# Second batch's first two LN1 product chunks in a hand-written order of column and tile

## The chip, the cores and the metric

One NeuronCore of a Trainium2 chip runs the whole kernel. The metric is the device time of one execution in microseconds (us). A lower number is better.

## What is computed

The reference has two residual stages over x of shape (2 batches, 1024 rows, 2048 columns):

```python
x = x + tanh(g_xattn) * (fake_quant(layernorm(x)) @ fake_quant(ctx))     # ctx: (2, 2048, 2048)
x = x + tanh(g_ffn) * scale * (weighted(layernorm(x)) @ ffn_kernel)      # ffn_kernel: 2048 x 2048, 0 or 1
```

`fake_quant` rounds to 256 levels and back; `weighted` multiplies the last 20% of the columns by -4. "LN1" below is the first layer norm with its rounding, the left operand of the first product.

## The kernel before

**Tiles.** Each batch has 8 tiles of 128 rows (`MT`, index m), and the 2048 columns of the output are 4 chunks of 512 (`NC`, index c). A chunk of ctx, made of 8 granules of 256 rows, lies centered in one of two slots of `A2`. Chunks are numbered C = 4b + c, so the second batch (b = 1) has chunks 4 to 7, its granules are 32 to 63, and chunk C uses slot C % 2.

**A product of stage one** (`product1`, line 902) multiplies tile m of the rounded LN1 (`A1T`) with chunk c: 16 matmuls of 128x512 into one of four PSUM banks `Y`. It takes bank y % 4, where y = `g1(b, c, m)` is the product's place in the order. It waits until the last two transposed quarters of its tile have landed (line 914), until the granules of its chunk are there, and until `y_taken` says that the product four places earlier was taken from its bank (line 917).

**Taking.** VectorE's `take1` (line 1218) adds a finished product to X (line 1225). `groups` (line 1253) takes the products of a chunk tile by tile. In chunks 1 to 3 of a batch each tile first gets `pre` (line 1202, instruction at line 1215), which adds a rank-one correction and the column sums of ctx to X; `scale_corr` (line 1196) scales those sums after TensorE's `column_sums(C)` (line 926) has put them in the `corr` banks. VectorE executes the list written in its block, one entry after another, and an entry with a wait holds all that are behind it.

**The second batch's start.** Stage two of the first batch ends with plain products (`product2`). Beside them the second batch's LN1 tiles are made, one after another: statistics on VectorE (`stats1`), a scale from GpSimd (`rstd1`), rounding in quarters on VectorE (`u_round`, line 1131), centering on ScalarE (`u_center`, line 751), and a transposing DMA from SyncE's queue (`turn_a1`, line 391). The last two tiles, m = 6 (L = 14) and m = 7 (L = 15), are made after that, while TensorE is already in the second batch. On VectorE the takes of the first products stand between the parts of this work (lines 1601 to 1609), and the takes of m = 3 to 7 stand behind `row_beta` of tile 7 (line 1608).

**Order of products before.** All eight tiles of chunk 4, then all eight of chunk 5, and so on. `column_sums(C)` stands behind the first product of each chunk from 5 on, so those of chunk 5 are behind the ninth product.

**Chunk 6.** ScalarE's `quantized(6)` (line 865) scales granules with `ctx_scale` (line 701) and centers them into `A2` with `ctx_center` (line 706). Chunk 6 goes into the slot of chunk 4, so `a2_free(6)` (line 709) first waits until TensorE has finished the product of chunk 4 with tile 7, by its place in the order:

```python
def a2_users_done(C):
    b, c = divmod(C, NC)
    return g1(b, c, MT - 1) + 1
```

VectorE adds up the granules of chunk 6 in `acc` (`ctx_sum`, line 1175, instruction at line 1180), each after ScalarE has centered it. These sums stand beside chunk 5's takes: `beside_chunk(6)` (line 1265) clears `acc` at m = 0, adds granules 48 and 49 at m = 1, and one granule at each m from 2 to 7. Beside m = 1, 3, 5 and 7 there is also one of VectorE's steps of `pack_t` (line 1354), in which the ffn matrix is combined for the later stage (lines 1369, 1371, 1373, 1375). Within a tile the order on VectorE is: what stands beside it, `pre` of the next tile, `take1`.

**After it.** Chunks 6 and 7 and then the second batch's second stage (`product_s`, line 1000) follow on TensorE.

Of the kernel before, what the change touches and what calls it, by code (L numbers as in the profile page):

```python
# [6 lines left out]
def gated_quant_ffn_kernel(nc, x, ctx_in, scalars, kw, out):  # L7
# [23 lines left out]
    MT = S // P  # L31
    KT = K // P
    W = 512
    NC = D // W
# [14 lines left out]
    PLAIN = 2 * EARLY  # L49
# [9 lines left out]
    with st:  # L59
# [99 lines left out]
        def pc(i):  # L159
# [72 lines left out]
                  6: [((12, q),) for q in range(NC)], 7: [((13, q),) for q in range(NC)]}  # L232
        first_groups = [(0, 0), (0, 1), (0, 2), (1, 2), (1, 0), (1, 1), (0, 3), (0, 4), (1, 3), (0, 5), (1, 4), (0, 6),
                        (0, 7), (1, 5), (1, 6), (1, 7)]
        PE_TURNS = 3
        flipped = corr[:, 2:4, :].rearrange("p c n -> p (c n)").bitcast(BF16).rearrange("p (t q) -> p t q", q=P)
        ident = a1[:, 0, 0:P]

        def g1(b, c, m):

            if b == 0 and c < 2:
                return first_groups.index((c, m))
            return b * (2 * MT - PLAIN) * NC + c * MT + m

        def g2(b, m, q):

# [114 lines left out]
        def _(sp):  # L361
# [21 lines left out]
            def turn_tile(L):  # L383

                sp.wait_ge(a1_ready, units(L) + 1)
                sp.dma_start_transpose(A1T[:, :, L, :], aw[L % 2]).then_inc(a1_turned[L % 2], 16)
# [18 lines left out]
            for name in ("x0 g0 g1 g2 g3 x1 g4 g5 g6 g7 x2 g8 g9 x3 g10 g11 x4 g12 g13 g14 g15 x5 x6 x7").split():  # L405
                (load_x if name[0] == "x" else load_ctx)(int(name[1:]))
            for L in range(PE_TURNS, MT):
                turn_tile(L)
# [490 lines left out]
        def _(pe):  # L899
            pe.wait_ge(const_ready, CONSTS)  # L900

            def product1(b, c, m, first=0, end=KT):
                C, y, L = b * NC + c, g1(b, c, m), b * MT + m


                granular = m == 0 or (b == 0 and c < 2 and end - first < KT)
                if first == 0:
                    if not granular:
                        pe.wait_ge(*a2(NG * (C + 1)))
                    if b == 0:  # L910
                        pe.wait_ge(a1_turned[m % 2], a1_turns(m) + 16)
                    else:
                        for q in (NC - 2, NC - 1):
                            pe.wait_ge(a1_turned[q % 2], a1_turns(L, q) + 16)
                    if y >= 4:

                        pe.wait_ge(y_taken, y - 3)
                for t in range(first, end):
                    if granular and t % GK == 0:
                        pe.wait_ge(*a2(NG * C + t // GK + 1))  # L920
                    last = nc.tensor.matmul(Y[y % 4][:, :], A1T[:, t, m, :], A2[:, C % 2, t, :],  # L921
                                            start=(t == 0), stop=(t == KT - 1))
                if end == KT:
                    last.then_inc(y_ready, 1)

            def column_sums(C):

                if C >= NC:

                    pe.wait_ge(pre_ready, PRES[0])  # L930
                if C:
                    pe.wait_ge(*summed_up(C))
                else:
                    pe.wait_ge(*a2(NG * (C + 1)))
                parts = GK if C else KT
                for t in range(parts):
                    src = acc[:, t, :] if C else A2[:, C % 2, t, :]
                    last = nc.tensor.matmul(corr[:, C % NC, :], ones[:, :], src,  # L938
                                            start=(t == 0), stop=(t == parts - 1))
                last.then_inc(corr_raw, 1)  # L940
# [59 lines left out]
            def product_s(i, k, j):  # L1000

                n = i * NOP + k
                bank = bank_of(i, k, j)
                made = T_WEIGHTS[phase(i)]
                rhs = (KW[:, 0:KH, 0:H], KW[:, KH:KT, 0:H], made["T2"], made["T1"], made["T3"], KW[:, KH:KT, H:D],
                       made["T4"])[k]
                r = 2 * (n - EARLY * NOP * phase(i)) + j
                if r < 4:
                    pe.wait_ge(y_taken, g1(phase(i), NC - 1, 4 + r) + 1)
                elif r < 8:  # L1010
                    pe.wait_ge(pre_ready, sum(PRES[:phase(i) + 1]))
                else:
                    i0, k0 = divmod(n - 4, NOP)
                    if k0 == 0:
                        pe.wait_ge(s_copied, 2 * i0 + j + 1)
                    else:
                        pe.wait_ge(s_taken, after_take(i0, ("X11", "U2", "X22a", "U3", "X12", "X21")[k0 - 1], j))
                if leads(i) and k in (2, 3, 4, 6):
                    pe.wait_ge(t_ready, ({2: 4, 3: 8, 4: 12, 6: 16}, {2: 28, 3: 20, 4: 24, 6: 32})[phase(i)][k])
                if n == 0 and j == 0:  # L1020
                    for half_in in kw_in:
                        pe.wait_ge(half_in, 16)
                pe.wait_ge(s_turned[hl_of(n)], hl_turns(n))
                moved = ring[slot_of(n)].rearrange("p (h t c) -> p h t c", h=2, c=P)
                for t in range(HU):
                    for h in range(2):
                        last = nc.tensor.matmul(bank, moved[:, h, t], rhs[:, t, j * W:(j + 1) * W],  # L1027
                                                start=(t == 0 and h == 0), stop=(t == HU - 1 and h == 1))
                last.then_inc(s_ready, 1)

            for b in range(B):
                for c in range(2 if b == 0 else 0, NC):
                    for m in range(MT):
                        product1(b, c, m)
                        if m == 0 and b * NC + c > NC:
                            column_sums(b * NC + c)
                        if b == 0 and (c, m) in ((2, 3), (3, 0)):
                            column_sums(c)

                if b == 0:  # L1040
                    for i in range(EARLY):
                        for k in range(NOP):
                            for j in range(2):
                                product_s(i, k, j)
                    for m in range(PLAIN, MT):
                        for q in range(NC):
                            product2(m, q)
                            if m == 6 and q == 1:
                                column_sums(NC)
# [8 lines left out]
        def _(dve):  # L1058
# [143 lines left out]
            def pre(b, c, m):  # L1202


                first, end = PRE_SPANS[b][c]
                dve.wait_ge(corr_ready, b * NC + end)
                dve.wait_ge(beta_ready, b * MT + m + 1)
                if b == 0 and c < NC - 1:
                    dve.wait_ge(y_taken, max(g1(b, i, m) for i in range(first, end)) + 1)
                elif first < c:  # L1210

                    dve.wait_ge(y_taken, g1(b, c - 1, m) + 1)
                xs = X[:, m, first * W:end * W]
                cs = corr[:, first:end, :].rearrange("p c n -> p (c n)")
                nc.vector.scalar_tensor_tensor(xs, xs, beta[:, m:m + 1], cs, ALU.add, ALU.add)\  # L1215
                    .then_inc(pre_ready, 1)

            def take1(b, c, m):

                y = g1(b, c, m)  # L1220
                if c in PRE_SPANS[b] and (b or c == NC - 1):
                    dve.wait_ge(pre_ready, b * PRES[0] + MT * sorted(PRE_SPANS[b]).index(c) + m + 1)
                dve.wait_ge(y_ready, y + 1)
                xs = X[:, m, c * W:(c + 1) * W]
                nc.vector.scalar_tensor_tensor(xs, Y[y % 4][:, :], pc(AL), xs, ALU.mult, ALU.add)\  # L1225
                    .then_inc(y_taken, 1)
# [26 lines left out]
            def groups(b, c, ms, beside=lambda m: None):  # L1253


                ms = list(ms)
                if c in PRE_SPANS[b]:
                    pre(b, c, ms[0])
                for m, after in zip(ms, ms[1:] + [None]):
                    beside(m)  # L1260
                    if after is not None and c in PRE_SPANS[b]:
                        pre(b, c, after)
                    take1(b, c, m)
# [342 lines left out]
            for q in range(NC):  # L1606
                u_round(2 * MT - 1, q, 1, MT - 1)
            row_beta(2 * MT - 1, MT - 1, 1)
            groups(1, 0, range(3, MT))
            scale_corr(NC)  # L1610
            scale_corr(NC + 1)

            def beside_packing(C, steps):
                sums = beside_chunk(C)

                def beside(m):
                    sums(m)
                    if m in steps:
                        pack_t(1, steps[m])
                return beside  # L1620

            groups(1, 1, range(MT), beside_packing(6, {1: 0, 3: 1, 5: 2, 7: 3}))
            scale_corr(NC + 2)
            groups(1, 2, range(MT), beside_packing(7, {1: 4}))

# [77 lines left out]
```

## Time and profile before

| | |
|---|---|
| device time, median of 3 runs | 670.61 us (669.28 to 672.05) |
| time of the profiled execution | 669.4 us |
| its span, first to last instruction | 667.7 us |
| TensorE busy | 643.8 us, 96% of the span |
| VectorE busy | 483.8 us, 72% |
| ScalarE busy | 284.7 us, 43% |
| GpSimd busy | 188.4 us, 28% |
| mean granted TensorE clock | 0.997 |

The profiled execution's own time is 1.7 us more than its span and 1.2 us less than the median. In the rows further down PE is TensorE, DVE is VectorE, ACT is ScalarE, POOL is GpSimd and SPq is SyncE's queue. A timeline line gives the start, the length, the engine, the source line, the operation with output and inputs, the number of instructions merged, and in brackets the idle time before it with what ended it. Ends of matmuls are modelled, so the distance from one start to the next tells more than the length.

### The profile page before, as it was taken

Reading aid. Unit: us, or ns where it says so; the run is one execution under the profiler, and the core shown is the slowest. Engines: PE = TensorE matmul, PEld = TensorE weight load, DVE = VectorE, ACT = ScalarE, POOL = GpSimd, SP = SyncE. Lnnn points to the kernel's source line nnn. Section 1 sums busy time; section 2 is a strip of 40 time slices with the busy share of each in tenths; the row PEclk is TensorE's granted clock in tenths of the full one; section 3 lists DMA queues with packets and bytes.
Section 4 is the critical chain, followed back from the end, with each engine's and each line's share of the span. In section 5 each row is a group of like instructions: output and inputs, shape, how many; then the busy total and the mean of one; then the engine's idle time right before and its main releaser. Section 6 shows DMA issues by size and latency. Waiting matters only on the chain. (4 is left out here: it accounts for less than half of the span.)

```text
span 667.7 us, 8431 instructions
## 1 busy us (share of the span) xinstructions
PE 643.8 (96%) x3078; PEld 295.3 (44%) x3078; DVE 483.8 (72%) x726; ACT 284.7 (43%) x293; POOL 188.4 (28%) x251
## 2 busy tenths in 40 slices
PE   3979989999999999999999999999999999999997
PEld 3534434444444444444444444444444444444443
DVE  4996499997987986577625569959888998655131
ACT  4765464184923145547645183646661311111000
POOL 1377586422324340111101000002241624123121
PEclk9989999999999999999999999999999999999999
DMA  8999972035177979798996364001556677736103
GB/s 304 401 340 254 280 245 97 1 60 98 32 140 191 274 204 266 193 217 198 310 208 157 59 233 127 1 1 31 98 95 124 159 170 121 184 63 169 53 0 127
DMA packets 156634, 104.90 MB, mean 157 GB/s; under 512 B 133808, under 2 KB 133808, under 8 KB 152624
## 3 DMA queue, kind: packets, MB, share of 16 engines
q1 hardware_dynamic: 156448, 104.35, 60.9%
q8 instruction: 25, 0.41, 0.3%
q14 instruction: 17, 0.14, 0.1%
q10 hardware_dynamic: 144, 0.00, 0.0%
HBM read 54.53 MB, written 16.78 MB: 107 GB/s over the span
## 5 line engine op out<-in xcount | busy, mean ns | idle before, releaser
L921 PE MATMUL Y<-A,A1T 128*128 128x512 bf16 x1024 | 225.6, 381 | 7.6 <-issue 2.9
L921 PEld LDWEIGHTS Y<-A,A1T 128*128 128x128 bf16 x1024 | 99.5, 98 | 131.5 <-issue 9.3
L957 PE MATMUL Y<-KW,XT 128*128 128x512 fp8e4 x512 | 111.0, 380 | 0.1
L620 POOL TENSOR_TENSOR X<-X,A 128x512 f32<-128x512 f32 x48 | 70.2, 1482 | 134.7 <-DVE A L1443 73.6
L1100 DVE BATCH_NORM_STATS2 bn<-X 128x6 f32<-128x512 f32 x128 | 78.9, 679 | 4.3 <-issue 4.1
L957 PEld LDWEIGHTS Y<-KW,XT 128*128 128x128 f16 x512 | 50.0, 98 | 60.8 <-issue 0.6
L1225 DVE SCALAR_TENSOR_TENSOR X<-Y,par,X 128x512 f32<-128x512 f32 x64 | 46.8, 745 | 18.4 <-PE Y L921 18.4
L701 ACT ACTIVATE cq<-stage,par 128x1024 uint8<-128x1024 f32 x44 | 52.6, 1228 | 17.6 <-DVE A L1165 11.0
L1027 PE MATMUL Y<-KW,XT 128*128 128x512 fp8e4 x256 | 56.1, 379 | 0.4 <-DMA XT<-hl 0.4
L576 POOL TENSOR_TENSOR w<-mv,par 128x1 f32<-128x1 f32 x16 | 5.0, 310 | 169.1 <-DVE mv L1104 169.1
L706 ACT ACTIVATE A<-cq,par 128x1024 bf16<-128x1024 uint8 x40 | 43.9, 1139 | 17.8 <-PE Y L921 17.2
L751 ACT ACTIVATE a<-uq,par 128x512 bf16<-128x512 uint8 x32 | 22.9, 716 | 64.9 <-DVE uq L1131 41.9
L1215 DVE SCALAR_TENSOR_TENSOR X<-X,beta,corr 128x512 f32<-128x512 f32 (+1 forms) x48 | 43.4, 916 | 0.7
L610 POOL TENSOR_TENSOR acc<-acc,A 128x1024 f16<-128x1024 f16 x18 | 43.0, 2389 | 2.6
L1027 PE MATMUL corr<-KW,XT 128*128 128x512 fp8e4 x192 | 42.1, 379 | 0.0
L1437 DVE SCALAR_TENSOR_TENSOR X<-corr,par,X 128x512 f32<-128x512 f32 x30 | 21.1, 741 | 26.5 <-PE corr L1027 26.3
L561 POOL TENSOR_TENSOR w<-mv,par 128x1 f32<-128x1 f32 x16 | 3.6, 222 | 124.9 <-DVE mv L1104 124.8
L1027 PEld LDWEIGHTS Y<-KW,XT 128*128 128x128 f16 x256 | 24.9, 98 | 30.9 <-DVE X L1225 0.9
L1027 PE MATMUL Y<-KW,A1T 128*128 128x512 fp8e4 x160 | 35.4, 380 | 0.0
L1437 DVE SCALAR_TENSOR_TENSOR X<-Y,par,X 128x512 f32<-128x512 f32 x30 | 21.4, 742 | 17.6 <-PE Y L1027 14.2
L1027 PEld LDWEIGHTS corr<-KW,XT 128*128 128x128 f16 x192 | 18.8, 98 | 22.6
L1027 PE MATMUL Y<-A1T 128*128 128x512 fp8e4 x128 | 28.3, 380 | 0.0
(128 smaller groups left out, 799.8 us busy)
## 6 DMA issues: line engine op xcount, KB each, us to landing
stage<-in_ctx SPq DMA_DIRECT2D x48, 512.0 KB, 6.0
X<-in_x SPq DMA_DIRECT2D x16, 1024.0 KB, 7.8
out<-X SPq DMA_DIRECT2D x15, 1024.0 KB, 5.0
KW<-in_ctx SPq DMA_DIRECT2D x16, 512.0 KB, 9.3
KW<-in_L_ffn_kernel SPq DMA_DIRECT2D x2, 2048.0 KB, 10.4
A1T<-a SPq DMA_TRANSPOSE x32, 4.9
out<-X SPq DMA_DIRECT2D x1, 512.0 KB, 2.6
out<-X SPq DMA_DIRECT2D x2, 256.0 KB, 2.5
```

Source lines behind the costliest of these rows:

```text
L610: gt(acc[:, :, :], granule(0) if j == 1 else acc[:, :, :], granule(j), ALU.add).then_inc(acc_pool, 1)
L620: gt(xs, xs, u_temp[:, j], ALU.add).then_inc(s_added, 1)
L701: nc.scalar.activation(cq(g, s), src, ACT.Relu, bias=pc(Z2), scale=pc(R2)).then_inc(c_scaled, 1)
L706: nc.scalar.activation(A2[:, slot, bass.ds(j * GK, GK), :], cq(g, s), ACT.Identity, bias=pc(N2)).then_inc(a2_ready, 1)
L751: nc.scalar.activation(a1[:, q % 2], uq[:, q % 2], ACT.Identity, bias=pc(N1), accum_out=rs1[:, p, q:q + 1]).then_inc(a1_ready, 1)
L921: last = nc.tensor.matmul(Y[y % 4][:, :], A1T[:, t, m, :], A2[:, C % 2, t, :], start=(t == 0), stop=(t == KT - 1))
L957: last = nc.tensor.matmul(Y[q % 4][:, :], XT[:, m % 2, t // UK, h, t % UK, :], KW[:, t, q * W:(q + 1) * W], start=(t == 0 and h == 0), sto ...
L1027: last = nc.tensor.matmul(bank, moved[:, h, t], rhs[:, t, j * W:(j + 1) * W], start=(t == 0 and h == 0), stop=(t == HU - 1 and h == 1))
L1100: last = nc.vector.bn_stats(bn[:, k, q], src[:, q * W:(q + 1) * W])
L1215: nc.vector.scalar_tensor_tensor(xs, xs, beta[:, m:m + 1], cs, ALU.add, ALU.add)\
L1225: nc.vector.scalar_tensor_tensor(xs, Y[y % 4][:, :], pc(AL), xs, ALU.mult, ALU.add)\
L1437: nc.vector.scalar_tensor_tensor(xs, bank_of(i, k, j), pc(AF), xs, ALU.mult, ALU.add)\
```

## The change

In the second batch TensorE multiplies chunks 4 and 5 in the order of a new list `second_groups` of (c, m): six tiles of c = 0, two tiles of c = 1, and then in turns (0, 6), (1, 2), (0, 7), (1, 3), before the rest of c = 1. `g1` gives each of these products its place in that list. `column_sums(5)` stays behind the product (1, 0), which is now the seventh. VectorE takes six tiles of c = 0 before it scales the two chunks' column sums, and then follows the list; what stood beside a tile of c = 1 (`pre`, the sums of chunk 6, the packing) stands ahead of that tile's take, with `pre` of the same tile first. Chunks 6 and 7 and everything on the other engines are written as before; ScalarE's wait in `a2_free` goes by `g1`.

```diff
--- before.py
+++ after.py
@@ -232,6 +232,8 @@
                   6: [((12, q),) for q in range(NC)], 7: [((13, q),) for q in range(NC)]}
         first_groups = [(0, 0), (0, 1), (0, 2), (1, 2), (1, 0), (1, 1), (0, 3), (0, 4), (1, 3), (0, 5), (1, 4), (0, 6),
                         (0, 7), (1, 5), (1, 6), (1, 7)]
+        second_groups = [(0, 0), (0, 1), (0, 2), (0, 3), (0, 4), (0, 5), (1, 0), (1, 1), (0, 6), (1, 2), (0, 7), (1, 3),
+                         (1, 4), (1, 5), (1, 6), (1, 7)]
         PE_TURNS = 3
         flipped = corr[:, 2:4, :].rearrange("p c n -> p (c n)").bitcast(BF16).rearrange("p (t q) -> p t q", q=P)
         ident = a1[:, 0, 0:P]
@@ -240,7 +242,10 @@
 
             if b == 0 and c < 2:
                 return first_groups.index((c, m))
-            return b * (2 * MT - PLAIN) * NC + c * MT + m
+            m += c * MT
+            if b == 1 and c < 2:
+                m = second_groups.index((c, m - c * MT))
+            return b * (2 * MT - PLAIN) * NC + m
 
         def g2(b, m, q):
 
@@ -1029,10 +1034,14 @@
                 last.then_inc(s_ready, 1)
 
             for b in range(B):
-                for c in range(2 if b == 0 else 0, NC):
+                for c, m in [] if b == 0 else second_groups:
+                    product1(b, c, m)
+                    if (c, m) == (1, 0):
+                        column_sums(NC + 1)
+                for c in range(2, NC):
                     for m in range(MT):
                         product1(b, c, m)
-                        if m == 0 and b * NC + c > NC:
+                        if m == 0 and b == 1:
                             column_sums(b * NC + c)
                         if b == 0 and (c, m) in ((2, 3), (3, 0)):
                             column_sums(c)
@@ -1606,7 +1615,7 @@
             for q in range(NC):
                 u_round(2 * MT - 1, q, 1, MT - 1)
             row_beta(2 * MT - 1, MT - 1, 1)
-            groups(1, 0, range(3, MT))
+            groups(1, 0, range(3, 6))
             scale_corr(NC)
             scale_corr(NC + 1)
 
@@ -1619,7 +1628,12 @@
                         pack_t(1, steps[m])
                 return beside
 
-            groups(1, 1, range(MT), beside_packing(6, {1: 0, 3: 1, 5: 2, 7: 3}))
+            beside_second = beside_packing(6, {1: 0, 3: 1, 5: 2, 7: 3})
+            for c, m in second_groups[6:]:
+                if c:
+                    pre(1, 1, m)
+                    beside_second(m)
+                take1(1, c, m)
             scale_corr(NC + 2)
             groups(1, 2, range(MT), beside_packing(7, {1: 4}))
```

## Rows read from the trace of the kernel before

**Rows 1.** The page: busy time of each engine. Then the waits of TensorE.

```profile
PE 643.8 (96%) x3078; PEld 295.3 (44%) x3078; DVE 483.8 (72%) x726; ACT 284.7 (43%) x293; POOL 188.4 (28%) x251
...
PE Y L921 <- DMA A1T<-a: 1.6, 1, 1.6
...
PE Y L1027 <- DMA XT<-hl: 0.4, 1, 0.4
```

**Rows 2.** Timeline of TensorE at batch two: start, length, then the instruction.

```profile
356.78 24.34 PE L921 MATMUL Y<-A,A1T 128*128 128x512 bf16 x112
382.69 7.07 PE L921 MATMUL Y<-A,A1T 128*128 128x512 bf16 x32 [1.57 <-DMA A1T<-a]
389.60 0.60 PE L938 MATMUL corr<-acc,ones 128*128 128x512 f16 x2
390.03 27.79 PE L921 MATMUL Y<-A,A1T 128*128 128x512 bf16 x128
417.65 0.59 PE L938 MATMUL corr<-acc,ones 128*128 128x512 f16 x2
```

**Rows 3.** Timeline of VectorE, while the last tile is made.

```profile
371.87 0.68 DVE L1225 SCALAR_TENSOR_TENSOR X<-Y,par,X 128x512 f32<-128x512 f32 x1
...
379.77 0.16 DVE L1142 TENSOR_REDUCE par<-rs 128x1 f32<-128x4 f32 x1 [3.41 <-ACT a L751]
...
380.16 2.71 DVE L1225 SCALAR_TENSOR_TENSOR X<-Y,par,X 128x512 f32<-128x512 f32 x4
```

**Rows 4.** Timeline of ScalarE, from the last tile to chunk 6.

```profile
378.93 0.72 ACT L751 ACTIVATE a<-uq,par 128x512 bf16<-128x512 uint8 x1 [0.23 <-DMA A1T<-a]
...
386.34 4.26 ACT L706 ACTIVATE A<-cq,par 128x1024 bf16<-128x1024 uint8 x4 [6.60 <-PE Y L921]
390.52 4.62 ACT L701 ACTIVATE cq<-stage,par 128x1024 uint8<-128x1024 f32 x4
395.04 4.25 ACT L706 ACTIVATE A<-cq,par 128x1024 bf16<-128x1024 uint8 x4
```

**Rows 5.** Timeline of VectorE, in the second chunk of batch two.

```profile
394.08 0.74 DVE L1225 SCALAR_TENSOR_TENSOR X<-Y,par,X 128x512 f32<-128x512 f32 x1
394.74 1.48 DVE L1180 TENSOR_TENSOR acc<-acc,A 128x1024 f16<-128x1024 f16 x2
396.13 1.22 DVE L1369 TENSOR_SCALAR XT<-KW 128x4096 uint16<-128x4096 uint16 x1
397.27 1.28 DVE L1215 SCALAR_TENSOR_TENSOR X<-X,beta,corr 128x1024 f32<-128x1024 f32 x1
398.46 0.74 DVE L1225 SCALAR_TENSOR_TENSOR X<-Y,par,X 128x512 f32<-128x512 f32 x1
...
402.17 2.29 DVE L1371 TENSOR_TENSOR XT<-XT,KW 128x4096 uint16<-128x4096 uint16 x1
404.38 1.28 DVE L1215 SCALAR_TENSOR_TENSOR X<-X,beta,corr 128x1024 f32<-128x1024 f32 x1
...
415.78 0.69 DVE L1180 TENSOR_TENSOR acc<-acc,A 128x1024 f16<-128x1024 f16 x1
416.38 1.23 DVE L1375 TENSOR_SCALAR XT<-KW 128x4096 uint16<-128x4096 uint16 x1
417.52 0.75 DVE L1225 SCALAR_TENSOR_TENSOR X<-Y,par,X 128x512 f32<-128x512 f32 x1
418.29 0.76 DVE L1200 TENSOR_SCALAR corr<-corr,par 128x512 f32<-128x512 f32 x1
```

**Rows 6.** Timeline of TensorE near the start of the kernel.

```profile
39.73 38.28 PE L921 MATMUL Y<-A,A1T 128*128 128x512 bf16 x168 [2.89 <-issue]
```

**Rows 7.** Stretches there: length, busy time by engine, granted clock (PEclk), DMA.

```profile
38.50:39.00 0.50, 0.00 (x0) 0.00 (x0) 0.50 (x2) 0.41 (x1) 0.42 (x2) 1.00 1.02 414
39.20:39.40 0.20, 0.00 (x0) 0.00 (x0) 0.20 (x1) 0.20 (x1) 0.20 (x1) 0.50 0.84 348
...
42.40:42.60 0.20, 0.20 (x2) 0.00 (x0) 0.20 (x1) 0.20 (x1) 0.20 (x2) 0.51 1.17 492
42.60:42.80 0.20, 0.20 (x2) 0.10 (x1) 0.20 (x1) 0.20 (x1) 0.20 (x1) 1.00 0.69 287
```

## The prediction

> **What bounds the kernel now.** I read the page's busy times first: TensorE is busy for 96% of the span [rows 1], so a microsecond in which it stands still is a microsecond of the result, unless it stood still already. Its waits come next. Among them is one of 1.6 us in the kind of product that the change reorders, for a transposed LN1 tile; stage two of the second batch has one of 0.4 us at its first product [rows 1]. The timeline then places the first wait: 112 matmuls (seven products, places 0 to 6) run from 356.78, then tile 7's product starts at 382.69 [rows 2]. Eight products from 390.03 to 417.65 give 3.45 us a product, so tile 7's product would have started at 356.78 + 7 x 3.45 = 380.95. The true stall is thus 1.74 us. After it TensorE shows no break: a pair of column sums costs 0.43 us (389.60 to 390.03), and the next product follows [rows 2]. What TensorE loses here isn't given back later, for all that follows waits for it.
>
> Three other readings matter. VectorE goes strictly by its list: it reaches the takes of tiles 3 to 6 only at 380.16, behind the reduction for tile 7, which starts at 379.77 [rows 3]. ScalarE starts to center chunk 6 at 386.34, released by TensorE's tile 7 product, and needs 4.26 us for four granules, 4.62 to scale four more and 4.25 to center those [rows 4]. VectorE has no pause in chunk 5: it adds granules 48 and 49 at 394.74, packs at 396.13 and takes tile 1 at 398.46 [rows 5]. Those sums come 8.4 us after ScalarE began, so today they wait for nothing.
>
> **Part 1: tile 7 is asked for later.** It moves from place 7 to place 10, tile 6 from 6 to 8. The tile is there by 382.69 [rows 2]; place 10 begins at 356.78 + 10 x 3.45 + 0.43 = 391.7. The wait of 1.74 us goes, with 9 us to spare. What is late next: place 7 needs the bank of place 3, taken from 380.16 to about 380.9 [rows 3, 5] (a take lasts 0.74). Place 7 can begin at 380.95 + 0.43 = 381.4, since chunk 5's column sums now stand before it. No wait, but only by half a microsecond. Gain: 1.74 us. No DMA is added or removed; SyncE's list is unchanged. Its loads of granules 56 to 59 do follow ScalarE's scaling of 52 to 55, and move with it.
>
> **Part 2: the slot of chunk 4 comes free later.** ScalarE may overwrite it only after chunk 4's last product, now place 10 of 16 instead of 7. With no stall, place 10 ends at 356.78 + 11 x 3.45 + 0.43 = 395.2. Before, ScalarE began 0.2 us after tile 7's product by start times (386.34 against 382.69 + 3.45) [rows 2, 4]; so it begins at 395.4. It has nothing else to do from about 379.7 on, so nothing of chunk 6 can be drawn ahead.
>
> **Part 3: who is queued behind that.** The sums of granules 48 and 49 and a packing step stand beside tile 1 of chunk 5, ahead of its take. That take was the tenth; now it is the eighth, place 7. On VectorE the chain is: six takes done by 382.2, two scalings of the corrections, `pre` of tile 0, clearing `acc`, take of place 6, `pre` of tile 1: about 387.5. There it meets granule 48, which isn't centered before 395.4 + 1.1 = 396.5. It waits 9 us, which by itself costs nothing. But behind it stands the take of place 7, and TensorE needs that bank at place 11, at 395.2. Places 8, 9 and 10 need only takes up to place 6, so TensorE gets through place 10, which it must, or ScalarE would never be released.
>
> The chain from there: centering four granules takes 4.26, one alone 1.13, so 1.04 each after the first [rows 4]; granule 49 is ready at 395.4 + 1.13 + 1.04 = 397.6. Its sum 0.7 (half of 394.74 to 396.13), the packing 1.14 (396.13 to 397.27), the take 0.74 [rows 5]: 400.2. TensorE starts place 11 there instead of at 395.2: a new stall of 5.0 us, in which nothing covers it.
>
> **Part 4: VectorE's backlog.** From 399.5 it has chunk 5's takes in one row, with `pre` of tile 2 (1.19) and two takes (0.66 each) more than the row from 398.46 to 417.52 had (19.06) [rows 5]. The last take begins at 399.5 + 19.06 + 2.5 = 421.1. TensorE needs: take of place 9 by 407.2 (ends 403.4), of place 11 by 414.1 (ends 408.7, behind the 2.2 us packing, 402.17 to 404.38), and the sum of granule 55, 1.74 us ahead of the last take, done by 421.1 for the next column sums (ends 420.1). All met, the last with 1 us. Cost nothing; if VectorE were a microsecond slower, TensorE would lose what is beyond that.
>
> **Part 5: the clock.** A stall of 5 us does not occur in this trace between products; the nearest is one of 2.89 us ahead of 39.73 [rows 6]. The granted clock falls inside it, from 1.00 at 39.0 to 0.50 from 39.2 on, and is 1.00 again from 42.6 [rows 7]: the lower of the two levels, 1.2 GHz. Matmuls ran at half speed from 39.73 to 42.6, which cost (42.6 - 39.73) / 2 = 1.4 us. Bounds for our stall: nothing (the 1.57 us wait at 382.69 left the clock alone: 112 matmuls before it and 32 behind it at the same pace, [rows 2]), and 1.4 x 5.0 / 2.89 = 2.5 if the loss grows with the gap. A gain is excluded, as the clock is at its higher level. I take 1.4, the row that it is nearest to.
>
> The Trainium skill ("TensorE: Matmul & The Clock Gate", Part 1: The HAM clock gate) says that the low clock is the default and that only sustained activity releases it, and that the chip's judgement runs free of the kernel's own start, so that the number of slow matmuls differs from run to run. By that rule the same stall could cost anything in the bounds above; by the one row it costs 1.4.
>
> **Sum.** -1.74 + 5.0 = +3.3; with the clock +4.7. The profiled execution took 669.4, so 674.1 for it; the median of the runs is 1.2 higher, at 670.61, which gives 675.3. That is my forecast.
>
> **Rivals.**
> *A, the stall without the clock.* TensorE loses 3.3 us net and stays at its higher level: 673.9. For it: one short wait here did it no harm. Against: a gap of 2.89 us already did, and this one is longer. 0.10. This is on the edge of what can be told apart.
> *B, VectorE becomes the bound in chunk 5.* The column sums of chunk 6 have 1.0 us of room, 2.4 if the clock fell, as TensorE then comes later. Should VectorE's 21.6 us of part 4 (19.06 + 2.5) take 15% longer, 3.2 us, TensorE loses 0.8 us on top: 676.1. For it: VectorE has no pause there. Against: ScalarE's centering lay beside the same work before, at these durations [rows 4, 5]. 0.05.
> *C, the other side: faster.* The sums of granules 48 and 49 don't hold take 7, because ScalarE has these granules ready by 387.5. Then only part 1 is left: 670.61 - 1.74 = 668.9. The point from which it decides is the start of the centering: the chain of part 3 from there to the take's end is 1.13 + 1.04 + 0.7 + 1.14 + 0.74 = 4.75 us, so a start after 395.2 - 4.75 = 390.4 makes TensorE wait. Before, it was at 386.34 [rows 4]; the change ties it to the end of place 10 at 395.2. For it speaks only that no such wait is seen today. 0.03.
> *D, the change doesn't do what it says:* tile 7's wait stays because the order before place 10 is broken by another wait. Place 7 clears its bank by 0.5 us only; if the takes behind tile 7's reduction come later than that, some of the 1.74 us stays: up to 1.2 us more, 676.5. 0.07.
>
> **Numbers.** Forecast 0.75, A 0.10, B 0.05, C 0.03, D 0.07. About 0.5% (3.35 us, so 673.96) is what a measurement of this kernel can tell from no change. The forecast, B and D lie beyond it; A lies on the line and goes half to each side, and 0.07 of the forecast's 0.75 (a small clock loss on a median that comes out low) stays within. C is a gain of 0.3% and so within, but for 0.01. Faster 0.01, same 0.05 + 0.07 + 0.02 = 0.14, slower 0.85. Range: low end 673.0 (A, less 0.9 for the scatter of the medians, whose three runs lie 1.3 below to 1.4 above), high end 677.8 (3.3 + 2.5 on 670.61, and 1.4 of scatter), which takes in B and D.
>
> **What would show it.** In the changed kernel's timeline TensorE runs seven products from 356.8, then column sums, then four products with no wait for a DMA; then an idle of about 5 us before place 11, released by a take of VectorE. ScalarE's centering of chunk 6 begins at about 395.4; VectorE waits some 9 us for it, from 387.5, ahead of the sum at line 1180. The granted clock shows 0.50 in or behind the stall, for some 1 to 3 us of matmuls. From column sums 6 on the traces are the same but for a shift. It would be wrong if there were no idle at place 11, if VectorE's wait were short, or if TensorE gained time back later, which nothing in the trace lets it do.

## The result, and the profile after

The changed kernel takes 675.47 us (median of 20 runs, 673.69 to 679.71) against 671.0 us (median of 20, 668.33 to 673.71): a ratio of 1.0079, 95% interval 1.0063 to 1.0094. It is slower by 5.3 us (0.0079 x 671.0), 4.2 to 6.3 by the interval. The two medians are only 4.5 us apart and the two means 5.4 (676.4 and 671.0): the 20 times of the changed kernel fall into two groups, and the median is close to the gap between them. The forecast was a median of 675.3 and +4.7 us.

The profiled execution took 679.1 us, with a span of 677.4. This is one of the upper ones of the 20 times, and not all of its distance to the 667.7 of before belongs to the change. TensorE's waits in it, longest first (in total, times, longest):

```profile
PE Y L926 <- DVE X L1234: 4.9, 1, 4.9
PE corr L943 <- POOL acc L615: 3.1, 1, 3.1
...
PE Y L926 <- DVE A L1174: 1.7, 1, 1.7
```

The 4.9 us is new. The wait for the transposed tile 7 [rows 1] is gone. The wait of 3.1 us for GpSimd's sums was 1.3 before; it lies at 127 us, in the first batch, and is taken up further down. TensorE's timeline in the second batch, to be laid beside [rows 2]:

```profile
360.67 24.34 PE L926 MATMUL Y<-A,A1T 128*128 128x512 bf16 x112
384.84 0.59 PE L943 MATMUL corr<-acc,ones 128*128 128x512 f16 x2
385.28 13.98 PE L926 MATMUL Y<-A,A1T 128*128 128x512 bf16 x64
404.14 23.35 PE L926 MATMUL Y<-A,A1T 128*128 128x512 bf16 x96 [4.89 <-DVE X L1234]
427.33 0.59 PE L943 MATMUL corr<-acc,ones 128*128 128x512 f16 x2
427.76 27.79 PE L926 MATMUL Y<-A,A1T 128*128 128x512 bf16 x128
455.39 0.59 PE L943 MATMUL corr<-acc,ones 128*128 128x512 f16 x2
```

Seven products (112 matmuls) from 360.67, chunk 5's column sums, and then four products (64 matmuls) without a break: tile 7 is waited for no more. Place 11 should have begun at 385.28 + 4 x 3.45 = 399.1 and began at 404.14, which is the stall of 5.05 us. The batch itself started 3.9 us later than in the first profile (360.67 against 356.78), ahead of anything that the change touches. So kernels are best compared by a stretch: from the start of chunk 4 to the column sums of chunk 7 it is 445.71 - 356.78 = 88.93 us before (those column sums start at 445.71) and 455.39 - 360.67 = 94.72 us after, 5.8 us more.

VectorE in the same stretch, beside [rows 3, 5]:

```profile
384.15 2.06 DVE L1234 SCALAR_TENSOR_TENSOR X<-Y,par,X 128x512 f32<-128x512 f32 x3
...
390.10 1.27 DVE L1224 SCALAR_TENSOR_TENSOR X<-X,beta,corr 128x1024 f32<-128x1024 f32 x1
400.47 0.69 DVE L1189 TENSOR_TENSOR acc<-acc,A 128x1024 f16<-128x1024 f16 x1 [9.10 <-ACT A L711]
401.51 0.69 DVE L1189 TENSOR_TENSOR acc<-acc,A 128x1024 f16<-128x1024 f16 x1 [0.35 <-ACT A L711]
402.12 1.22 DVE L1378 TENSOR_SCALAR XT<-KW 128x4096 uint16<-128x4096 uint16 x1
403.25 1.40 DVE L1234 SCALAR_TENSOR_TENSOR X<-Y,par,X 128x512 f32<-128x512 f32 x2
...
423.08 0.68 DVE L1189 TENSOR_TENSOR acc<-acc,A 128x1024 f16<-128x1024 f16 x1
```

The six takes' last three start at 384.15, `pre` of tile 1 at 390.10, and then comes the empty place of 9.10 us that ends when ScalarE has centered granule 48. The sums of granules 48 and 49, the packing and the take of place 7 (403.25, two takes merged) follow in the order of the list. TensorE starts at 404.14, as the first of these two takes ends. ScalarE, beside [rows 4]:

```profile
399.29 4.26 ACT L711 ACTIVATE A<-cq,par 128x1024 bf16<-128x1024 uint8 x4 [15.55 <-PE Y L926]
```

It had been idle for 15.55 us, and was released by TensorE's place 10. From 399.29 to 404.14 are 4.85 us, against the 4.8 that the prediction added up.

The clock behind the stall, by stretches (length, busy time of PE, PEld, DVE, ACT and POOL, granted clock, DMA):

```profile
402.00:403.00 1.00, 0.00 (x0) 0.00 (x0) 1.00 (x2) 1.00 (x2) 0.00 (x0) 0.67 0.00 0
404.00:404.50 0.50, 0.36 (x1) 0.14 (x2) 0.50 (x1) 0.50 (x1) 0.00 (x0) 0.50 0.00 0
...
408.50:409.00 0.50, 0.50 (x3) 0.17 (x2) 0.50 (x2) 0.50 (x1) 0.00 (x0) 0.50 0.76 258
409.00:409.50 0.50, 0.50 (x3) 0.18 (x2) 0.50 (x2) 0.50 (x2) 0.00 (x0) 0.83 0.71 229
409.50:410.00 0.50, 0.50 (x4) 0.21 (x3) 0.50 (x2) 0.50 (x1) 0.00 (x0) 1.00 0.95 201
```

The clock falls to 0.50, the lower level of 1.2 GHz, at about 402.3, in the stall, and is back at 1.00 by 409.2. The six products behind the stall (96 matmuls) took 427.33 - 404.14 = 23.19 us; at the higher level they take 20.71 (e3 and e6 below). That is 2.5 us.

### The profile page after: what moved, and what is told of

Same layout as the page of the kernel before. It is cut to its first block, busy times and chain, and to the rows that moved or that the text cites. A ratio compares the mean times of both kernels' runs of the same rounds, so it can differ in the third digit from the quotient of the medians.

```text
span 677.4 us, 8430 instructions
## 1 busy us (share of the span) xinstructions
PE 647.2 (96%) x3078; PEld 295.7 (44%) x3078; DVE 482.9 (71%) x726; ACT 284.6 (42%) x293; POOL 192.1 (28%) x251
## 4 chain that ended last, share of the span: by engine, by line
PE 79%; DMA 7%; DVE 4%; POOL 3%; issue 2%; SPq 2%; ACT 1%; ACTq 0%; DVEq 0%; POOLq 0%
PE Y L926 28%; PE Y L1032 22%; PE corr L1032 20%; PE Y L962 8%; DMA A1T<-a 4%; POOL acc L615 3%; DMA KW<-in_ctx 2%; DVE A L1174 2%; SPq L378 1%; DVE bn L1109 1%; SPq L368 1%; ACT a L756 1%; DMA XT<-hl 0%; PE corr L943 0%; ACT A L711 0%
## 5 line engine op out<-in xcount | busy, mean ns | idle before, releaser
L926 PE MATMUL Y<-A,A1T 128*128 128x512 bf16 x1024 | 230.0, 386 | 11.0 <-DVE X L1234 4.9
L615 POOL TENSOR_TENSOR acc<-acc,A 128x1024 f16<-128x1024 f16 x18 | 44.9, 2494 | 2.6
L1189 DVE TENSOR_TENSOR acc<-acc,A 128x1024 f16<-128x1024 f16 x32 | 21.8, 683 | 9.7 <-ACT A L711 9.4
```

The source lines that it names most:

```text
L615: gt(acc[:, :, :], granule(0) if j == 1 else acc[:, :, :], granule(j), ALU.add).then_inc(acc_pool, 1)
```

## The experiments

All ran beside the kernel before. The stretch is the one just named; where a run's trace lacks the first record of the batch, its start is taken one matmul (0.22 us) earlier. "Lost to the clock" is what the affected products took over 3.45 us each.

| | ratio to before (95% interval) | stretch | less before's 88.93 | TensorE idle in it | lost to the clock |
|---|---|---|---|---|---|
| the kernel before, second profile (e8) | | 88.78 | -0.15 | 1.43 | 0 |
| the changed kernel | 1.0079 (1.0063 to 1.0094) | 94.72 | +5.79 | 4.89 | 2.5 |
| the same again (e5) | 1.0077 (1.0045 to 1.0109) | 93.80 | +4.87 | 4.89 | 1.5 |
| e6, filler in the stall | 1.0065 (1.0041 to 1.0090) | 92.24 | +3.31 | none over 0.2, filled | 0 |
| e7, packing earlier | 1.0069 (1.0043 to 1.0095) | 92.80 | +3.87 | 3.76 | 1.7 |
| e3, (0, 7) at place 9 | 0.9991 (0.9972 to 1.0010) | 88.79 | -0.14 | 1.44 | 0 |
| e4, (0, 7) at place 8 | 0.9971 (0.9949 to 0.9993) | 87.28 | -1.65 | none over 0.2 | 0 |
| the same again (e11) | 0.9971 (0.9948 to 0.9994) | 87.32 | -1.61 | none over 0.2 | 0 |
| e2, sums later | 0.9959 (0.9940 to 0.9979) | 87.33 | -1.60 | none over 0.2 | 0 |
| the same again (e10) | 0.9985 (0.9964 to 1.0005) | 87.24 | -1.69 | none over 0.2 | 0 |
| e1, before with a late release | 1.0045 (1.0021 to 1.0069) | 93.58 | +4.65 | 1.75 + 2.63 | 1.7 |
| e9, e1 with packing earlier | 1.0011 (0.9989 to 1.0033) | 89.05 | +0.12 | 1.69 | 0 |

**e3 and e4: how far chunk 4's last product stands from the take.** Two orders of the same 16 products.

```diff
 second_groups = [(0, 0), (0, 1), (0, 2), (0, 3), (0, 4), (0, 5), (1, 0),
-                 (1, 1), (0, 6), (1, 2), (0, 7), (1, 3), (1, 4), (1, 5), (1, 6), (1, 7)]
+                 (1, 1), (0, 6), (0, 7), (1, 2), (1, 3), (1, 4), (1, 5), (1, 6), (1, 7)]   # e3
+                 (0, 6), (0, 7), (1, 1), (1, 2), (1, 3), (1, 4), (1, 5), (1, 6), (1, 7)]   # e4
```

> The changed kernel with (0, 7) and (1, 2) exchanged: chunk 4's last product stands at place 9 instead of 10, the take of (1, 1) still at place 7. Theory 1: centering starts 3.45 us earlier, so the stall ahead of place 11 is 5.0 - 3.45 = 1.6 us, net -0.2 us against the kernel before (ratio 1.000), if the clock is not lost in it; with a clock loss of 1.4 us in part of the runs up to 1.002. Rival (the cost belongs to taking turns, not to the distance between the two places): as the changed kernel, 1.007.

> The changed kernel with the order (1, 0), (0, 6), (0, 7), (1, 1), (1, 2): chunk 4's last product at place 8, the take of (1, 1) behind it at place 9. Theory 1: centering starts at about 388.5, the take of (1, 1) ends at about 393.3 and is needed at place 13, so no stall; tile 7 is asked for at 384.8, 2.1 us after it is there, so that wait is gone too: ratio 0.9975. Rival (the tile 7 wait only moves, or the takes behind tile 7's reduction take its place): ratio 1.000.

TensorE's timeline of e3:

```profile
357.46 24.34 PE L926 MATMUL Y<-A,A1T 128*128 128x512 bf16 x112
...
397.48 20.88 PE L926 MATMUL Y<-A,A1T 128*128 128x512 bf16 x96 [1.44 <-DVE X L1234]
418.19 0.59 PE L943 MATMUL corr<-acc,ones 128*128 128x512 f16 x2
```

In e3 TensorE is idle for 1.44 us ahead of place 11. By start times, as the 5.05 was taken, the stall is 397.48 - (382.06 + 4 x 3.45) = 1.6 us, as expected; there is none in e4. The stretches are -0.14 and -1.65 us against before, the ratios 0.9991 and 0.9971. One product earlier takes 3.45 us off the stall. In e4, where tile 7 of chunk 4 stands two places earlier and the take of (1, 1) two places later, nothing is left of it; which of the two moves is needed isn't told apart there. Both kernels still take turns between the chunks, and the rivals' 1.007 and 1.000 did not come.

**e2: the same products, the sums out of the takes' way.** The sums of granules 48 to 50 and the first packing step move behind the takes of (1, 1) and (1, 2).

```diff
                 if c:
                     pre(1, 1, m)
-                    beside_second(m)
+                    for k in {0: (0,), 1: (), 2: (), 3: (1, 2, 3)}.get(m, (m,)):
+                        beside_second(k)
                 take1(1, c, m)
```

> The changed kernel, in which VectorE does the sums of granules 48 to 50 and the first packing step ahead of the take of (1, 3) instead of (1, 1) and (1, 2); products and their order as in the changed kernel. Theory 1: no take up to place 10 waits for ScalarE any more, the stall of 5 us is gone, and so is the 1.74 us wait for tile 7: 1.7 us less than before, ratio 0.9975, and TensorE shows no idle between 357 and 430. Rival (the alternating order overloads VectorE, or costs by itself): ratio over 1.002.

TensorE's timeline:

```profile
357.93 24.34 PE L926 MATMUL Y<-A,A1T 128*128 128x512 bf16 x112
382.10 0.59 PE L943 MATMUL corr<-acc,ones 128*128 128x512 f16 x2
382.67 34.69 PE L926 MATMUL Y<-A,A1T 128*128 128x512 bf16 x160
417.20 0.59 PE L943 MATMUL corr<-acc,ones 128*128 128x512 f16 x2
```

ScalarE, then VectorE:

```profile
396.68 4.27 ACT L711 ACTIVATE A<-cq,par 128x1024 bf16<-128x1024 uint8 x4 [15.31 <-PE Y L926]
```

```profile
389.03 1.50 DVE L1234 SCALAR_TENSOR_TENSOR X<-Y,par,X 128x512 f32<-128x512 f32 x2
...
398.54 1.48 DVE L1189 TENSOR_TENSOR acc<-acc,A 128x1024 f16<-128x1024 f16 x2
```

From 357.93 to the column sums of chunk 6 there is no break over 0.2 us: 382.67 to 417.20 are ten products of 3.45 us. The order of products is exactly the changed kernel's, and chunk 4's slot comes free as late as there: ScalarE begins 38.8 us after the start of the batch (396.68 against 357.93), and 38.6 in the changed kernel (399.29 against 360.67). Yet VectorE takes place 7 at 389.03, long before it, and the loss is gone. What cost the time is that sums which wait for ScalarE stood ahead of that take in VectorE's list.

**e7: one link of the chain taken out.**

```diff
-            beside_second = beside_packing(6, {1: 0, 3: 1, 5: 2, 7: 3})
+            beside_second = beside_packing(6, {0: 0, 3: 1, 5: 2, 7: 3})
```

> The changed kernel, with VectorE's packing step of 1.14 us moved from behind the sums of granules 48 and 49 to ahead of the take of (1, 0), where VectorE has 9 us to spare. Theory 1: it is part of the chain that ends the stall, so the stall shrinks by 1.1 us, to 3.9, and the time by as much: ratio 1.006 if the clock behaves as before. Rival (the chain is ScalarE's alone, VectorE's part is hidden): stall unchanged at 5.0.

```profile
399.45 22.57 PE L926 MATMUL Y<-A,A1T 128*128 128x512 bf16 x96 [3.76 <-DVE X L1234]
```

In TensorE's timeline the idle time ahead of place 11 is 3.76 us instead of 4.89: 1.13 us less for a packing step of 1.14. VectorE's part of the chain is paid for in full. The ratio, 1.0069, does not by itself tell this kernel from the changed one.

**e6 and e5: the price of the clock.** e6 puts work into the stall, with results that nobody reads; e5 is the changed kernel again.

```diff
                     if (c, m) == (1, 0):
                         column_sums(NC + 1)
+                    if (c, m) == (0, MT - 1):
+                        for _ in range(22):
+                            nc.tensor.matmul(corr[:, 3, :], ones[:, :], A1T[:, 0, 0:4, :].rearrange("p m q -> p (m q)"),
+                                             start=True, stop=True)
```

> The changed kernel, with 22 matmuls of 128x512 whose results nobody reads put between places 10 and 11, about 4.75 us of work inside the stall of 5.0 us. Clock theory: the take, and so the start of place 11, stays where it is, but the clock keeps its higher level, so all that was lost to it (about 1.4 us by the forecast, 2.5 us in the first profile) comes back: 672.5 to 674, the upper group disappears, ratio to before about 1.005. Rival (the clock plays no part in the time): same as the changed kernel, 1.008.

> The changed kernel once more, unaltered, for another profile and more runs: its 20 runs fall into two groups, around 674.5 and 678.7 us. Theory 1: the stall ahead of place 11 is 5.0 us in this profile too, as it hangs on the order alone. The clock theory: what differs between the groups is how much time at the lower clock they hold; a profile of the lower group shows less of it behind the stall than the 2.5 us that TensorE lost in the first profile. Rival (the groups come from the start of the kernel, where GpSimd's sums and the wait at 92 us differ): the loss behind the stall is the same in both groups.

TensorE's timeline of e6, then of e5:

```profile
398.97 4.91 PE L1043 MATMUL corr<-A1T,ones 128*128 128x512 bf16 x22
404.03 20.88 PE L926 MATMUL Y<-A,A1T 128*128 128x512 bf16 x96
424.75 0.59 PE L943 MATMUL corr<-acc,ones 128*128 128x512 f16 x2
```

```profile
405.17 22.43 PE L926 MATMUL Y<-A,A1T 128*128 128x512 bf16 x96 [4.89 <-DVE X L1234]
427.43 0.59 PE L943 MATMUL corr<-acc,ones 128*128 128x512 f16 x2
```

In e6 the 22 matmuls fill the gap, and place 11 starts where it would have: 404.03 is 5.06 us after 398.97, where place 10 hands over to the filler. The six products behind it take 424.75 - 404.03 = 20.72 us, so the clock kept its level, and the stretch is +3.31 us over before. That is the prediction's +3.3 with the clock's part taken away. e6's median, 674.45, lies somewhat above the 672.5 to 674 that were expected; its profile lost 1.7 us to the clock elsewhere, behind a wait at 127 us (below). In e5 the same six take 427.43 - 405.17 = 22.26 us, 1.5 lost, where the first profile lost 2.5: in e5 the clock fell only at about 405.0, just ahead of the first matmul. The stall was 4.89 us idle in both. So the same stall costs one execution 1.5 us and another 2.5. The whole times of e5 and e6 don't settle it (their intervals overlap); the stretches do.

Whether this difference makes the two groups of the changed kernel's 20 runs stays open, for e5's profile (679.3 us) is of the upper group, as the first one was. The granted clock of each run says only that most of the time at the lower level lies elsewhere. The nine runs from 676.9 us up have 0.989 or 0.990, which is 13 to 15 us at the lower level over the whole execution; the eleven up to 675.7 have 0.991 to 0.997, 4 to 12 us. The stall's share was some 7 us in the first profile and some 3 in e5. One such place is seen in the profiles. TensorE around the column sums at about 105 and 125 us, before and after:

```profile
93.48 11.27 PE L921 MATMUL Y<-A,A1T 128*128 128x512 bf16 x50 [1.66 <-DVE A L1165]
...
123.72 0.60 PE L938 MATMUL corr<-acc,ones 128*128 128x512 f16 x2 [1.28 <-POOL acc L610]
```

```profile
93.75 12.96 PE L926 MATMUL Y<-A,A1T 128*128 128x512 bf16 x50 [1.67 <-DVE A L1174]
...
127.54 0.60 PE L943 MATMUL corr<-acc,ones 128*128 128x512 f16 x2 [3.14 <-POOL acc L615]
```

These are products of the first batch that no edit here touches. In both kernels TensorE had waited 1.66 us ahead of them. In the one execution the 50 matmuls behind the wait took 11.27 us, in the other 12.96 with the clock at 0.50 from about 95.2 to 98.5 us, and then GpSimd's sums were waited for 3.14 us instead of 1.28. That is 1.7 + 1.9 = 3.6 us. Of the 13 profiles, six show the longer form (the changed kernel, e1, e4, e5, e6 and e8, the kernel before among them) and seven the shorter one. Why GpSimd's sums end later still, by more than TensorE lost, was not tried. Behind the wait of 3.13 or 3.14 us itself, two of those six lose a further 1.7 us (e5 and e6) and four lose nothing. TensorE there in e5, then in the first profile of the changed kernel:

```profile
127.56 26.02 PE L926 MATMUL Y<-A,A1T 128*128 128x512 bf16 x112
```

```profile
127.98 24.34 PE L926 MATMUL Y<-A,A1T 128*128 128x512 bf16 x112
```

And e10, which has the shorter form, starts the second batch as late as the longer ones (360.6), after a wait of 2.10 us at 303 us with 1.7 us lost behind it. So there is more than one such place.

**e1 and e9: the late release without the new order.**

```diff
-                    act.wait_ge(y_ready, a2_users_done(C - 2))
+                    act.wait_ge(y_ready, a2_users_done(C - 2) + (3 if C == 6 else 0))
```

e9 has this too, and VectorE's first two packing steps go from tiles 1 and 3 of chunk 5 to its tile 0:

```diff
                     sums(m)
+                    if C == 6 and m == 0:
+                        pack_t(1, 0)
+                        pack_t(1, 1)
...
-            groups(1, 1, range(MT), beside_packing(6, {1: 0, 3: 1, 5: 2, 7: 3}))
+            groups(1, 1, range(MT), beside_packing(6, {5: 2, 7: 3}))
```

> The kernel before, with one edit: ScalarE's release for centering chunk 6 comes three products later, at place 10, as in the changed kernel; orders and takes stay as before. Theory 1 (the loss comes from a take that stands behind the sums of granules 48 and 49): those sums now wait for about 396.9 + 0.2 + 2.2 = 399.3, the take of place 9 ends at about 401.9, and TensorE needs it only at place 13, at 403.8. No stall, ratio to the kernel before 1.000, within 0.2%. Rival (a late release of the slot is by itself what costs, through ScalarE's later centering, loads or VectorE's backlog): 1.003 or more.

> As e1 (the kernel before with the release for chunk 6 three products later), but with the first two packing steps, 3.3 us of VectorE's work, moved from tiles 1 and 3 of chunk 5 to tile 0, ahead of its wait for granule 48. In e1 TensorE did not stall at place 13, but waited 2.63 us at the column sums of chunk 6 for the sum of granule 55, and lost 1.7 us of clock after it. Theory 1 as revised (a late release delays all of VectorE's list behind granule 48, and TensorE feels it at the first thing on that list that it needs): with 3.3 us taken out of that list the sum of granule 55 is in time, no wait at the column sums; from the start of chunk 4 to the column sums of chunk 7 the time is 88.9 us as before (e1: 93.6), ratio 1.000. Rival (the late release costs through ScalarE or the loads): the wait of 2 to 3 us stays, ratio 1.004.

TensorE's timeline of e1, then VectorE's, then TensorE's of e9:

```profile
394.50 27.79 PE L921 MATMUL Y<-A,A1T 128*128 128x512 bf16 x128
424.92 0.60 PE L938 MATMUL corr<-acc,ones 128*128 128x512 f16 x2 [2.63 <-DVE acc L1180]
425.35 29.48 PE L921 MATMUL Y<-A,A1T 128*128 128x512 bf16 x128
```

```profile
402.79 0.69 DVE L1180 TENSOR_TENSOR acc<-acc,A 128x1024 f16<-128x1024 f16 x1 [3.49 <-ACT A L706]
...
406.76 0.75 DVE L1225 SCALAR_TENSOR_TENSOR X<-Y,par,X 128x512 f32<-128x512 f32 x1
...
424.09 0.68 DVE L1180 TENSOR_TENSOR acc<-acc,A 128x1024 f16<-128x1024 f16 x1
```

```profile
390.30 27.79 PE L921 MATMUL Y<-A,A1T 128*128 128x512 bf16 x125
417.93 0.59 PE L938 MATMUL corr<-acc,ones 128*128 128x512 f16 x2
```

The expectation of e1 was wrong, and what it named as the rival is what was measured, in one of its three forms: 1.0045, by VectorE's backlog. Place 13 is indeed met in time (eight products from 394.50 without a break; the take of place 9 at 406.76), but the backlog reaches further. VectorE adds granule 55 only at 424.09, and the column sums of chunk 6 wait 2.63 us for it; then the clock falls too (29.31 us for eight products, 1.7 lost). In e9, with 3.3 us of packing out of that list, the idle time ahead of the column sums is gone, the stretch is 89.05 us, and the ratio holds 1. So a late release costs as soon as something that TensorE needs stands too close behind it in VectorE's list; by e9 ScalarE's later centering and the loads cost nothing by themselves. The prediction's part 4 had worked out just this limit (1 us of room for granule 55 when TensorE already stands still for 5). e1 took that standstill away, and what I expected of e1 left the limit out.

**e8, the kernel before, second profile.**

> The kernel before once more, for a second profile: whether the wait of 1.57 us for tile 7 lowers the clock in some executions. Forecast: it does not, TensorE's seven products before it and eight behind it keep 3.45 us each.

The wait for tile 7 is 1.43 us, and the eight products behind it keep 3.45 us. In none of the four profiles that have this wait (1.43 to 1.75 us) did it lower the clock, and neither did e3's of 1.44.

**e10 and e11: the two versions without the stall again.**

> e2 once more, beside e11 on one chip. From the start of chunk 4 to the column sums of chunk 7 TensorE needed 87.3 us in e2 against 88.9 before, which is the 1.6 us of the wait for tile 7; so 0.9976 is expected of the ratio, as against 0.9959 measured, whose interval holds it.

> e4 once more. In the same stretch it needed 87.3 us, as e2 did, so the same ratio of 0.9976 is expected, and no difference from e10; if moving the sums is worth something beyond the stall, e10 comes out lower by over 0.1%.

The stretches, 87.24 and 87.32 us, repeat those of e2 and e4. (0, 7) at place 8 is at 0.9971 twice, with both intervals below 1: it is faster than the kernel before by 0.3% and than the changed one by 1.1%. The late sums are at 0.9959 and 0.9985, on both sides of the 0.9976 that the stretch gives, and don't differ from it.

## Why the prediction was right, and where its sum was off

**Part 1, tile 7's wait goes (-1.74 us): shown.** e2, e4, e10 and e11 have only this part left and are 1.60 to 1.69 us shorter in the stretch. Place 7 met its bank, as forecast.

**Parts 2 and 3, the release and the take behind it (+5.0): shown.** The stall was 5.05 us, ScalarE began at 399.29 (395.4 + the 3.9 by which this batch started later), VectorE waited 9.10 us where "some 9" was written. e7 and e3 change one link and the distance, and the stall follows by 1.13 and 3.45. e2 takes the sums and the packing step from ahead of the take, and nothing is left of it; nor is there in e4.

**Part 4, the backlog costs nothing: so in this kernel.** The sum of granule 55 starts at 423.08, and the column sums at 427.33, late by the clock's loss. In e6, without that loss, the sum ends at 423.65 and the column sums start at 424.75: 1.1 us of room, where the prediction had 1.0. VectorE in e6:

```profile
422.97 0.68 DVE L1193 TENSOR_TENSOR acc<-acc,A 128x1024 f16<-128x1024 f16 x1
```

e1 shows that the limit is real.

**Part 5, the clock (+1.4): the direction right, the size a draw.** It was taken from the only row that there was, the gap of 2.89 us near the start, with 1.4 us lost. The stall lost 2.5 us in the first profile and 1.5 in the second. The row itself was one of two outcomes: the clock fell in this gap (2.8 to 3.1 us) in eleven of the 13 profiles, and kept its level in e2 and e9. TensorE in e2, and two stretches around it:

```profile
40.28 5.34 PE L926 MATMUL Y<-A,A1T 128*128 128x512 bf16 x24 [2.86 <-issue]
```

```profile
39.00:40.00 1.00, 0.00 (x0) 0.00 (x0) 1.00 (x2) 0.88 (x2) 0.92 (x3) 1.00 0.98 403
41.00:42.00 1.00, 1.00 (x6) 0.42 (x5) 0.65 (x2) 1.00 (x1) 0.92 (x3) 1.00 1.04 434
```

In such an execution of the kernel before, this row would have shown no loss. That 1.4 came as near as it did is in part luck. Over the runs the term comes to about 5.3 - 3.3 = 2.0, with the 1 us either way of the ratio's interval. The granted clocks allow that: their mean is 0.9925 in the 20 runs of the changed kernel and 0.9964 in the 76 of the kernel before that ran beside the experiments, and 0.0039 x 675 = 2.6 us is an upper estimate, since a low clock costs nothing while TensorE stands still. With 2.0 the sum of +4.7 is low by 0.6, and this term is where, for the others came out as written (+3.3 forecast, +3.31 in e6); but 0.6 is less than the runs can tell, as 4.7 lies in the interval of 4.2 to 6.3. The upper bound of 2.5 was reached. The rule of the Trainium skill that the prediction named ("TensorE: Matmul & The Clock Gate", Part 1), that the number of slow matmuls differs from run to run, agrees with these two profiles.

**The rivals.** A (no clock loss, +3.3) is what e6 brings about; neither profile of the changed kernel shows it. Single executions of that kind aren't excluded: five of the 20 have a granted clock of 0.997, which is about 4 us at the lower level in all, so that the stall can have cost them about 2 us at most, and none of them was profiled. B (VectorE as the bound) and D (the wait for tile 7 stays) did not occur. C (sums in time, a gain) needed the order of e2 or e4.

**Not foreseen:** that the kernel before itself varies by some 3.6 us from an event at 93 to 127 us. It widens the runs of every kernel here. How often it comes in each kernel wasn't counted, so that it moves no ratio is not shown; the stretches leave it out.

## What to carry to other kernels

When products are reordered, look for every count that says "the last user of this buffer is done": it moves with the order, and so does all that refills the buffer. Then look at what stands, on an engine that works strictly by its list, between the wait for that refill and the next result that the bound engine needs. A last user three places later cost one whole stall here, while moving three short sums and a packing step behind two takes, or the last user two places forward and ahead of (1, 1), gave the gain alone. A microsecond of room in the old order says nothing of the new one; add up the list from its new start.

## What the runs showed of the hardware

What a stall costs in clock depends on more than its length, and differs between executions of one program. The stall of 4.89 us cost 2.5 us in one execution and 1.5 in another. One of 3.76 cost 1.7 (e7), one of 2.63 cost 1.7 (e1) and one of 2.10 cost 1.7 (e10, at 303 us), each seen once. The gap near the start, 2.8 to 3.1 us, lowered the clock in eleven of 13 profiles and not in two. The wait of 3.13 or 3.14 us at 124 us was followed by a loss of 1.7 in two of six profiles. The wait of 1.66 us at 92 us was followed by one of 1.7 in six of 13, while waits of 1.43 to 1.75 us ahead of the second batch's products were followed by none in five. In the first profile of the changed kernel the clock fell 1.8 us ahead of the stall's end, in e5 only 0.2 us ahead of it. Matmuls whose results nobody reads, put into the gap, kept the clock up (e6), 1.6 us less in the stretch than e5.
